# Second attention layer of a two-layer model: the query made from one fp32 product, its rotation moved to a second latent product and a GpSimd sum

## The diff under test

The query's latent is now treated as the key's is. A second latent product with turned weights (`wrq`, the item "zr", 96 rows) follows the first; each is multiplied once by VectorE, by cos or by sin; GpSimd adds the two in its step 1; TensorE makes the query from that sum with one fp32 product instead of two. The item "zr" takes one more place in the rotation of the four banks, ahead of the transpose of the maxima. The sin operand now includes a bias of its own (`bbq`). The setup folds that bias and turns the weights of both q and k, and no longer builds `wqkr`. Beside this, the copy of the maxima into their high part is written as a `tensor_tensor` maximum of the tile with itself instead of `tensor_copy`.

```diff
-        fold(P, P, [(t["rot"], w["wqk"])],
-             lambda eng, p: [eng.tensor_scalar(w["wqkr"][:, :], p, -1.0, None, ALU.mult)])
+        fold(P, GROUPS, [(t["rot"], w["baq"])], copy_to(w["bbq"][:, :]))
...
-            turned = w["wzr"][:, :].rearrange("p (j two) -> p j two", two=2)
-            plain = w["wzk"][:, :].rearrange("p (j two) -> p j two", two=2)
-            dve.tensor_scalar(turned[:, :, 0], plain[:, :, 1], -1.0, None, ALU.mult)
-            dve.tensor_copy(turned[:, :, 1], plain[:, :, 0])
+            for s in "qk":
+                turned = w["wr" + s][:, :].rearrange("p (j two) -> p j two", two=2)
+                plain = w["wz" + s][:, :].rearrange("p (j two) -> p j two", two=2)
+                dve.tensor_scalar(turned[:, :, 0], plain[:, :, 1], -1.0, None, ALU.mult)
+                dve.tensor_copy(turned[:, :, 1], plain[:, :, 0])
...
-        ORDER = [((7, "q8"), (LEAD, 0), (5, "z"), (1, "turn")),
+        ORDER = [((7, "q8"), (LEAD, 0), (5, "z"), (5, "zr"), (1, "turn")),
...
+                    zu = unit_at(b, offset, 5)[2]
+                    if kb == 1 and inside(zu, UNITS):
+                        pool.wait_ge(drained, item(b, offset - 1, "zr")[0] + 1)
+                        pool.tensor_tensor(z_mixed[:, 0, :], z_mixed[:, 0, :], z_mixed[:, 1, :], ALU.add
+                                           ).then_inc(z_summed, 1)
...
-                def mix_z(b, offset):
+                def mix_z(b, offset, j):
...
-                    bank = drain(b, offset, "z")
-                    for i, angle in enumerate(("cos", "sin")):
-                        ins = dve.scalar_tensor_tensor(z_mixed[:, i, :], bank[:, :], w["baq"][:, g:g + 1],
-                                                       w[angle][:, :], ALU.add, ALU.mult)
-                    ins.then_inc(drained, 1)
+                    bank = drain(b, offset, j)
+                    i, bias, angle = (0, "baq", "cos") if j == "z" else (1, "bbq", "sin")
+                    dve.scalar_tensor_tensor(z_mixed[:, i, :], bank[:, :], w[bias][:, g:g + 1], w[angle][:, :],
+                                             ALU.add, ALU.mult).then_inc(drained, 1)
...
-                    dve.tensor_copy(m_parts[:, 0].bitcast(F32R), maxima[:, :, :]).then_inc(m_hi, 1)
+                    dve.tensor_tensor(m_parts[:, 0].bitcast(F32R), maxima[:, :, :], maxima[:, :, :], ALU.max
+                                      ).then_inc(m_hi, 1)
...
-                        mix_z(b, offset)
+                        mix_z(b, offset, "z")
+                        mix_z(b, offset, "zr")
...
-                    weights, i = {"z": ("wzq", 0), "ka": ("wzk", 1), "kb": ("wzr", 1)}[j]
+                    weights, i = {"z": ("wzq", 0), "zr": ("wrq", 0), "ka": ("wzk", 1), "kb": ("wrk", 1)}[j]
...
-                    pe.wait_ge(drained, item(b, offset - 3, "z")[0] + 1)
+                    pe.wait_ge(z_summed, u + 1)
...
-                    pe.matmul(ps_s[r][:, :], w["wqk"][:, :], z_mixed[:, 0, :], start=True, stop=False)
-                    pe.matmul(ps_s[r][:, :], w["wqkr"][:, :], z_mixed[:, 1, :], start=False, stop=True
-                              ).then_inc(s_mm, 1)
+                    pe.matmul(ps_s[r][:, :], w["wqk"][:, :], z_mixed[:, 0, :], start=True, stop=True).then_inc(s_mm, 1)
...
                         project(b, offset, "z")
+                        project(b, offset, "zr")
                         turn_m(b, offset)
```

More of the change, by code:

```diff
@@ L1910, in attend_latent @@
         x_hi, x_lo, x_in = S("x_hi"), S("x_lo"), [S(f"x_in{g}") for g in range(GROUPS)]
-        summed, q_hi, q_lo, k_hi, k_lo = S("summed"), S("q_hi"), S("q_lo"), S("k_hi"), S("k_lo")
+        z_summed, summed, q_hi, q_lo, k_hi, k_lo = S("z_summed"), S("summed"), S("q_hi"), S("q_lo"), S("k_hi"), S("k_lo")
         s_mm, exps, pv, o_copied, o_inv = S("s_mm"), S("exps"), S("pv"), S("o_copied"), S("o_inv")
@@ L2510, in build @@
         sb, _, _ = alloc(nc, ctx)
-        w = {n: sb(n, [P, P]) for n in ("ident", "tri", "wv1", "wqk", "wqkr", "cprojT", "ones", "wcq", "wck")}
-        for n in ("wzq", "wzk", "wzr"):
+        w = {n: sb(n, [P, P]) for n in ("ident", "tri", "wv1", "wqk", "cprojT", "ones", "wcq", "wck")}
+        for n in ("wzq", "wzk", "wrq", "wrk"):
             w[n] = sb(n, [3 * GH * HD, P], F32R)
@@ L2520, in build @@
             w[n] = sb(n, [P, HEADS * LAT])
-        for n in ("baq", "bak", "bbk"):
+        for n in ("baq", "bak", "bbq", "bbk"):
             w[n] = sb(n, [P, GROUPS])
```

## The computation

```python
def _rotate_half(x):
    xe = x[..., ::2]
    xo = x[..., 1::2]
    return jnp.stack((-xo, xe), axis=-1).reshape(x.shape)
...
    q_lat = q @ q2l_w.T + q2l_b
    k_lat = k @ kv2l_w.T + kv2l_b
    v_lat = v @ kv2l_w.T + kv2l_b
...
    q_lat = q_lat * cos + _rotate_half(q_lat) * sin
    k_lat = k_lat * cos + _rotate_half(k_lat) * sin
    q_for_k = q_lat @ wqk_w.T + wqk_b
    att = jnp.einsum('bhql,bhkl->bhqk', q_for_k, k_lat) * L ** (-0.5)
...
    att = jax.nn.softmax(att, axis=-1)        # causal
    y_lat = jnp.einsum('bhqk,bhkl->bhql', att, v_lat)
    y = y_lat @ l2o_w.T + l2o_b
```

## The kernel as it stood

| measure | value |
|---|---|
| median of 3 runs | 3144.14 us (3144.12 to 3144.68) |
| profiled execution | 3142.19 us, span of its trace 3140.2 us |
| TensorE busy over the span (PE) | 2713.0 us (86%) |
| VectorE busy (DVE) | 1995.6 us (64%) |
| ScalarE busy (ACT) | 1433.0 us (46%) |
| GpSimd busy (POOL) | 1111.7 us (35%) |

### Profiler output for the unedited kernel

How to read it: one execution, slowest core, us unless ns; L and a number is a source line. 1 busy time by engine, 2 the same in 40 slices (tenths; PEclk the granted TensorE clock), 3 DMA queues, 4 the chain that set the end, 5 groups by cost and what they waited for, 6 DMA issues and landing times. The chain is left out here.

```text
span 3140.2 us, 62476 instructions
## 1 busy us (share of the span) xinstructions
PE 2713.0 (86%) x15886; PEld 1854.2 (59%) x15886; DVE 1995.6 (64%) x4785; ACT 1433.0 (46%) x2253; POOL 1111.7 (35%) x1622
## 2 busy tenths in 40 slices
PE   4649999999999779999555999999999997999985
PEld 3425445455455479999442555555555555999974
DVE  3688888888888323222575877777777773333327
ACT  1316666666666422222441555555555554444431
POOL 1031111111111245530113666666666663554100
PEclk9969999999999889999556999999999998999995
DMA  6944444444444467652864776767767764777439
GB/s 222 275 74 70 68 72 71 73 71 73 71 74 69 138 217 212 210 158 71 234 206 99 164 166 159 171 158 166 165 156 168 168 156 117 228 230 225 134 92 278
DMA packets 517052, 465.57 MB, mean 148 GB/s; under 512 B 118416, under 2 KB 376304, under 8 KB 514672
## 3 DMA queue, kind: packets, MB, share of 16 engines
q1 hardware_dynamic: 471120, 396.42, 53.8%
q0 software_dynamic: 20000, 55.68, 4.9%
q10 hardware_dynamic: 25856, 12.59, 1.4%
HBM read 221.14 MB, written 115.41 MB: 107 GB/s over the span
## 5 line engine op out<-in xcount | busy, mean ns | idle before, releaser
L1539 DVE TENSOR_REDUCE d_maxima<-d_ps_m 128x1 f32<-128x512 f32 x1024 | 676.2, 688 | 106.7 <-PE d_ps_m L1612 96.6
L1504 ACT ACTIVATE d_probs<-d_ps_s 128x1024 f32<-128x1024 f32 x512 | 503.7, 1022 | 369.0 <-PE d_ps_s L1593 369.0
L2171 ACT ACTIVATE d_probs<-d_ps_s 128x512 f32<-128x512 f32 (+1 forms) x704 | 381.3, 561 | 307.6 <-PE d_ps_s L2371 304.2
L1612 PE MATMUL d_ps_m<-d_k,d_q 96*128 96x512 f32 x1024 | 397.6, 432 | 19.7 <-DVE d_ps_o L1520 19.2
L1018 PEld LDWEIGHTS c_ps_y<-c_down,c_hT 128*128 128x128 f32 x3328 | 405.5, 192 | 11.0
L1018 PE MATMUL c_ps_y<-c_down,c_hT 128*128 128x128 f32 x3328 | 406.0, 275 | 0.0
L1007 PE MATMUL c_ps_h<-c_xT,c_up 128*128 128x256 f32 x1664 | 400.4, 384 | 0.0
L2252 DVE CUSTOM_DVE_ANT_0 d_masked<-d_ps_m,mask 128x384 f32<-128x384 f32 (+1 forms) x512 | 302.8, 621 | 145.1 <-PE d_ps_m L2396 142.5
L1042 POOL DMA_INDIRECT routed<-c_y,c_tags x288 | 275.8, 958 | 291.1 <-DVE c_y L1117 216.2
L1472 POOL DMA_INDIRECT slots_in<-d_rows,d_index x128 | 124.0, 969 | 691.1 <-DMA d_rows<-xn 632.1
L1612 PEld LDWEIGHTS d_ps_m<-d_k,d_q 96*128 96x128 f32 x1024 | 196.0, 192 | 275.7 <-DVE d_maxima L1539 220.9
(11 more groups left out here) (292 smaller groups left out, 3529.3 us busy)
## 6 DMA issues: line engine op xcount, KB each, us to landing
d_qk<-d_parts SPq DMA_DIRECT2D x768, 128.0 KB
c_down<-in_down SPq DMA_DIRECT2D x152, 256.0 KB
d_x<-d_x_parts SPq DMA_DIRECT2D x192, 128.0 KB, 2.4
c_up<-in_up SPq DMA_DIRECT2D x76, 258.0 KB
c_up<-in_up SPq DMA_DIRECT2D x76, 256.0 KB
c_rows<-slots_in SPq DMA_DIRECT2D x144, 132.0 KB, 2.6
d_q<-q SPq DMA_DIRECT2D x128, 128.0 KB
d_rows<-xn SPq DMA_DIRECT2D x256, 64.0 KB, 2.3
```

The source lines that it names most:

```text
L1504: act.activation(probs[:, offset % PROBS, 2 * pair:2 * pair + 2, 0:wide], pair_scores(kb, pair), ACT.Exp, scale=L.scale).then_inc(exps, 1)
L1539: dve.tensor_reduce(maxima[:, h, qb:qb + 1], ps_m[r][:, :], AX.X, ALU.max).then_inc(drained, 1)
L1612: mm = pe.matmul(bank[:, 0:wide], q[g][0:M_ROW, h, qb * P:(qb + 1) * P], k[g][0:M_ROW, h, 0:wide], start=True, stop=True)
L2171: act.activation(probs[kb][:, i * heads:(i + 1) * heads, :], ps_s[r][:, 0:heads * wide].rearrange("p (h n) -> p h n", h=heads), ACT.Exp, s ...
```

## Measured

Slower: a run takes 2.2% more time than it did.

The changed kernel takes 3214.23 us (median of 4 runs, 3210.47 to 3215.53) against 3144.41 us before: a ratio of 1.0218, 95% interval 1.0205 to 1.0231, or 70 us slower. The forecast was 3066 us.

The account below looks back on a forecast made before the run. The prediction took TensorE as the bound in the second layer's attention. It expected 40 us from less TensorE work and 38 us from a shorter wait, together 78 us, giving about 3066 us, range 3040 to 3100.

Parts of the forecast that it names:

- The two-operand copy takes about 175 ns, so 0.83 us of VectorE go and most of TensorE's wait with them: Split of the maxima, second layer's attention: copy falls from 1004 to about 175 ns, saving 0.6 us a unit, 38 us.
- TensorE is busy for 91 of 100 us, so 0.62 us less work shows in full: Second layer's attention: one fp32 product (1.02 us) out, a 96-row product (0.40 us) in, saving 40 us over 64 units.
- GpSimd at 79% has room, and the sum's result is needed only two steps later: GpSimd's new 1.28 us sum raises it from 9.3 to 10.6 us of a unit of about 13.4.
- The other side that was named: GpSimd's sum delays masking and the key's low part, TensorE waits, unit grows 0.3 us, 3163 us; chance of slower 0.04.

## Afterwards

### Why the prediction was wrong

**The main cause.** The new 1.28 us sum on GpSimd, once a unit, costs 61 of the 70 us: with that sum alone left out the changed kernel took 3153 us instead of 3214. The forecast had priced it at nothing. GpSimd works through its list in a fixed order, so the sum pushes the sums behind it (low parts of query and key, the sum of the key) later, onto the moment when VectorE splits the row maxima into a high and a low part. Without the new sum the split's copy begins 0.01 us after the start of the key's sum, with it 0.54 us ahead of it (medians). The split's two small instructions do not run beside a GpSimd sum: a copy that needs 174 ns alone took 1600 ns on average, the subtraction behind it 930 ns (175 ns before). The 51 cases of the two that took over 0.3 us in the stretch from 1900 to 2500 us all ended 35 to 45 ns after a GpSimd sum or subtraction, although in the program neither of the two waits for a semaphore of GpSimd's. TensorE waits for that split before its transpose, 1.40 us a unit instead of 0.74.

The page "SBUF — State Buffer" of the Trainium skill, section "Who interferes with whom", says that a VectorE instruction with two SBUF inputs and a GpSimd instruction that reads SBUF exclude each other, that a copy in a two-port mode and GpSimd do so too, and that a reduction never contends on this chip. The trace agrees: 1600 and 930 ns for the two instructions with two inputs, 1615 ns for the plain copy in the same place, 170 ns for reductions of the same size beside the same sums. Whether the plain copy ran in a two-port mode no run shows.

**"The two-operand copy takes about 175 ns, so 0.83 us of VectorE go and most of TensorE's wait with them" (38 of the 78 us forecast): wrong.** I compared two instructions by their means and took the difference for the form. It was the place: the copy came first and waited for GpSimd's sum, the subtraction came after that sum had ended (during none of its 42 runs did GpSimd execute anything). The rows held the hint, since 1004 ns for 16 columns is not a matter of size; the copy's shortest case in the old kernel was 174 ns, its longest 2853. In every fourth unit, where GpSimd has two more sums behind the key's, it took 2843 ns on average, in the others 291 to 511 ns, and 26.6 of the 33.6 us that TensorE stood idle ahead of the transpose fell on those fourth units. So neither mean, of the copy or of the wait, described a unit. With the two-operand copy alone put into the old kernel, it took 1016 ns and the kernel 3144 us, unchanged; with the one-operand copy put back into the new kernel, 1615 ns and 3214 us. This half of the change does nothing. The wait itself was worth more than the forecast gave it, as the next step shows, but the form of the copy does not remove it.

**"TensorE is busy for 91 of 100 us, so 0.62 us less work shows in full" (40 of the 78 us): wrong.** The old kernel was paced by a loop in which TensorE's work was only one part: scores, exponentials, GpSimd's masking and sums, the split that queues behind them, TensorE's transpose. (Of these members the runs tested the split and the new sum; the rest is read from the program's order.) When TensorE reaches the split earlier it only waits longer: without the GpSimd sum, the new kernel's copy took 1848 ns, the wait 1.03 us a unit, and a unit 14.66 us as in the old one (14.62). What did pace it shows when the split is made of reductions that do not queue (with the low part filled with zeros, so the remainder of the maxima is left out): the old kernel fell to 3077 us, 68 us faster, and the new one to 3126, 88 us faster. The three kinds of query work against the two kinds of split:

| us | split as it was | split by reductions |
|---|---|---|
| old query work | 3144 | 3077 |
| new, without GpSimd's sum | 3153 | 3084 |
| new, with the sum | 3214 | 3126 |

Down each column the query's new products, without the sum, gain nothing (9 and 7 us slower), and GpSimd's sum costs 61 and 42 us. In the right column TensorE does have 0.37 us less to do in a unit, 12.55 instead of 12.92 us, but it stands idle 0.58 us longer, most of it for loads.

**"GpSimd at 79% has room, and the sum's result is needed only two steps later": the wrong question.** The deadline of the sum was met: the wait for GpSimd's new result does not appear among TensorE's waits. What counted was what the sum pushes back in a list of fixed order. The split is one thing; with the split made of reductions, the later low part of the key is the other. SyncE issues the loads of the next query, key and v behind it. It waited 32.0 us of 600 for that low part, 12.3 us without the sum; TensorE waited 42.2 us for the loads in 43 units, 25.1 us without the sum, and 2.8 us in the old kernel with the same split.

**The other side that was named** (GpSimd's sum delays the masking and the low part of the key, 3163 us) had the right instruction and the wrong receiver: in the changed kernel TensorE's waits charged to the masking are 0.2 us of 600, to the loads 4.1 us, to the split 53.1 us. The price was also too small: the unit grew by 1.05 us, not by 0.3, mostly because the clock was left out of it. TensorE had 0.62 us less work, yet its busy time did not fall. The rows from 1900 to 2500 us of the old kernel, of the new one without the sum and of the new one:

```profile
1900.00:2500.00 600.00, 554.02 (x3298) 327.15 (x3290) 470.95 (x1176) 333.64 (x638) 384.05 (x556) 0.97 0.71 164
1900.00:2500.00 600.00, 531.16 (x3239) 316.45 (x3237) 497.78 (x1168) 332.02 (x635) 381.31 (x554) 0.96 0.73 163
1900.00:2500.00 600.00, 517.28 (x3027) 312.53 (x3026) 487.49 (x1095) 311.51 (x591) 402.96 (x556) 0.92 0.68 152
```

With units 14.62, 14.66 and 15.67 us apart, TensorE is busy for 13.50, 12.97 and 13.51 us a unit. The last two do the same work on TensorE. The sum thus adds 0.48 us of idle time and 0.54 us of slower products to a unit, while the granted clock falls from 0.96 to 0.92. In one unit the clock stood at 0.56 to 0.61 for 4 us of dense products after TensorE had been idle for 1.31 us. So the longer wait is paid once as idle time and again, about as much, as slower products.

Not settled: in the kernels with reductions, how TensorE's remaining wait divides between GpSimd's later key, SyncE's order of loads and the place of "zr" among the banks. Neither that place nor another place of the sum in GpSimd's list was tried alone.

### What to carry to other kernels

When a small VectorE instruction has a mean far over its shortest case, look at the single cases, and at what GpSimd runs at their start and end, before changing its form: here a one-input reduction took 170 ns where copy, maximum and subtraction waited for a GpSimd sum. Before giving work to an engine with idle time, list what stands behind it in that engine's order and who waits for that; the idle share says nothing about it. A busy share of 92% does not show that an engine sets the pace: shortening its work by 0.62 us a unit gained nothing while a wait closed the loop.

### What the runs showed of the hardware

- A small VectorE instruction can be passed over by several GpSimd instructions in a row: the copy took up to 2.85 us in the old kernel and 4.27 us in the new, over sums of 1.25 to 1.29 us. The longest case in the new kernel (start us, us) began during the masking and ended with the third instruction that GpSimd started after it:

```profile
2011.98 0.63 POOL L2156 TENSOR_SCALAR_AFFINE_SELECT d_probs<-d_probs 128x512 f32<-128x512 f32 x1
2012.04 4.27 DVE L2299 TENSOR_TENSOR d_m_parts<-d_maxima 128x16 fp32r<-128x16 f32 x1
...
2012.59 1.25 POOL L2129 TENSOR_TENSOR d_k_sum<-d_k_mixed 128x512 f32<-128x512 f32 x1
...
2013.81 2.47 POOL L2148 TENSOR_TENSOR d_x_parts<-d_x_made,d_x_parts 128x512 fp32r<-128x512 f32 x2
```

- A reduction over an axis of length one copies a 128x16 tile from SBUF to SBUF, f32 to fp32r, in 170 ns with a GpSimd sum running; the plain copy of the same tile took 174 ns at its shortest and 1004 ns on average.
- With the split made of reductions in the old kernel the granted clock of the stretch rose from 0.97 to 1.00, at 97% busy.
